# Two-layer block with delta rule, experts, attention and FFN: beta turned, inversion by columns, products of constants in TensorE's waits, weights loaded ahead

## Chip, cores and metric

The kernel is one program on one NeuronCore of a Trainium2 chip. Its time is the device time of one execution in microseconds. Before the change three runs took 1691.03 to 1692.84 us, median 1691.95. The profiled execution is a separate one: it took 1705.32 us, of which 1703.6 us lie between the first and the last instruction.

## What is computed

Input is x of 4 batches x 512 tokens x 256 channels in fp32. Four sublayers follow one another; each takes a normalised x and its own output is normalised and added to x.

```python
# 1. delta rule, 16 heads of 16
q, k = l2n(heads(h @ Wq)) * dh ** -0.5, l2n(heads(h @ Wk)); v = heads(silu(h @ Wv)); beta = sigmoid(h @ Wb)
def step(S, (qt, kt, vt, bt)):
    delta = (vt - kt @ S) * bt
    S = S + outer(kt, delta)
    return S, qt @ S
o = rms_norm_per_head(scan(step, 0, ...)) @ Wo
# 2. experts: softmax over 64 experts, best 6 of each token, expert e: silu(x @ g) * (x @ v) @ o, plus a shared one
# 3. causal attention, 16 heads of 16, rotary positions
# 4. FFN: g = silu(x @ w_gate) * (x @ w_up), the 2 largest of every 4 kept, then @ w_down
```

## The kernel before

The program is a row of stages. Every stage is one function (`phase_...`) that opens a block in which each engine has its own instruction list, in order, tied to the others by semaphores. At the end of the stage its semaphores are cleared and all five engines meet at a barrier, SyncE among them (L117). Nothing of the next stage starts before. `pipeline` (L135) writes an engine's list: a few peeled steps, a loop of the unrolled body, and the tail; `Fori` loops branch back once per body. 

The delta rule works in chunks of C = 16 tokens: 32 chunks of each batch; a chunk index n covers 8 groups g (4 batches x 2 head groups) of 128 partitions (8 heads x 16).

- `phase_delta_project` (dp): projections, one tile of 128 tokens at a time, 16 tiles. `kvb` holds k, v, beta and a zero, 34 floats per head (KVW). SyncE loads the weights in this stage; TensorE waits for them first.
- `phase_delta_layout` (dl): scales q and k by their norms (VectorE), transposes them (TensorE, four transposes a tile), ScalarE and VectorE copy them to `kqt`. VectorE takes tiles in pairs. GpSimd copies scaled k back to `kvb`. SyncE stores `kvb` to DRAM in four pieces and waits for the stores.
- `phase_delta_scores` (ds): SyncE loads the 34 floats back as `mkv`, laid out by chunk, in 64 transfers (L484) and waits for them. Beside it, for each chunk, VectorE expands k into a block diagonal `kbd` (L461), TensorE makes k k' and k q' with 32 products of 32x32 (L529; 64 records, fp32 goes in two passes), and VectorE takes them into `att` and `mkv` (L505, L507). At the end VectorE multiplies all of `att` by beta, which came with `mkv` (L513).
- `phase_delta_invert` (di): inverts 256 unit triangular 16x16 matrices per partition group. `att` is transposed on TensorE, copied to `au`; then VectorE makes row i of the inverse from all rows above it: a product (L614) and a reduction (L617), 15 times. The result is transposed back and multiplied by beta (L622).
- `phase_delta_wy` (dw, the W stage): per chunk, W (L699) and X (L708), again 32 products each, between copies by ScalarE and expansions by GpSimd and VectorE. Unrolled by four chunks.
- `phase_delta_chain` (dc) runs over the chunks in order, `phase_delta_out` (do) projects.

`phase_update` adds the normalised result to x and takes statistics; it has no work for SyncE or TensorE. `phase_attention` (at) goes through 16 token tiles n, t = n mod 4 being the place in the batch; tile t has t+1 blocks of keys. A tile is four groups of four heads. Order: t = 3, 2, 1, 0 of batch 0, then of batch 1, and so on. Its instruction lists are written out without loops: scores of group k, values of group k-4, exponents of k-2. TensorE waits there first for the output weights. `phase_ffn` (ff) likewise waits for 3 MB of weights that it loads itself.

## Time and profile before

| | |
|---|---|
| median of three runs | 1691.95 us |
| profiled execution | 1705.32 us |
| its span | 1703.6 us |
| TensorE busy | 1266.4 us (74%) |
| VectorE busy | 900.2 us (53%) |
| ScalarE busy | 567.1 us (33%) |
| GpSimd busy | 608.1 us (36%) |
| granted TensorE clock, mean | 0.825 |

Engines are PE (TensorE matmuls), PEld (its weight loads), DVE (VectorE), ACT (ScalarE), POOL (GpSimd) and SP (SyncE, which here only issues transfers). In a row on a stretch stand its bounds and length, then for each engine busy time and count, the granted clock, the DMA share and GB/s. The busy share is a mean over stages of different kinds, so the stretches have to be looked at one by one. A row in order of time gives the start, the time taken and, in brackets, how long the engine was idle before it and what released it. `L117` or `PEq` as releaser stands for the barrier between stages. `x64` counts instructions merged in the row. The chain that ended last covers 14 us of the final stage only.

### The profile page before, as it was taken

What the parts mean: (1) busy time and instruction counts of PE and PEld (TensorE: products, weight loads), DVE (VectorE), ACT (ScalarE), POOL (GpSimd) and SP (SyncE); (2) the same over time, 40 slices, a digit from 0 to 9 for tenths busy, and PEclk for the clock granted to TensorE, in tenths of its full rate; (3) what the DMA queues carried; (4) which work ended last, traced back from release to release, by engine and by line L of the source; (5) the groups of instructions that cost most, each with busy time, mean ns of one, the idle gap of its engine ahead of it and who ended that gap; (6) DMA issues with size and microseconds to landing.
All of it is one profiled execution on the core that took longest, in us unless ns stands there. A gap on an engine that the chain in (4) does not pass through costs nothing. (4 is left out here: it accounts for less than half of the span.)

```text
span 1703.6 us, 50838 instructions
## 1 busy us (share of the span) xinstructions
PE 1266.4 (74%) x17045; PEld 900.3 (53%) x17046; DVE 900.2 (53%) x3040; ACT 567.1 (33%) x1477; POOL 608.1 (36%) x668
## 2 busy tenths in 40 slices
PE   4755105887544839999999992496999999289994
PEld 2445104775332317777777771264666756156663
DVE  3464595645889004454444444644455544366664
ACT  3521001433431103333333330342443435333333
POOL 0010101364137735666666662451111111134443
PEclk9955555998756959999999996695988969599997
DMA  2079700000013769999998666000000000100001
GB/s 79 0 127 65 130 0 3 0 1 6 1 59 133 255 207 277 241 230 236 231 233 197 108 101 172 20 1 7 2 1 2 2 1 2 74 1 0 0 0 49
DMA packets 120954, 138.70 MB, mean 81 GB/s; under 512 B 43680, under 2 KB 105504, under 8 KB 120608
## 3 DMA queue, kind: packets, MB, share of 16 engines
q1 hardware_dynamic: 67920, 78.75, 19.2%
q0 software_dynamic: 27648, 34.21, 12.1%
q10 hardware_dynamic: 25296, 24.59, 4.9%
q8 instruction: 51, 0.84, 0.2%
q14 instruction: 39, 0.32, 0.1%
HBM read 140.88 MB, written 56.38 MB: 116 GB/s over the span
## 5 line engine op out<-in xcount | busy, mean ns | idle before, releaser
L1319 POOL DMA_INDIRECT sum_dram<-ex_y,ex_idx x160 | 249.2, 1558 | 162.0 <-DVE ex_y L1438 105.5
L1379 PE MATMUL ex_p_gv<-ex_w,ex_xt 128*128 x640 | 217.3, 462 | 0.0
L1390 PE MATMUL ex_p_y<-ex_w,ex_ht 128*128 x640 | 164.1, 379 | 0.0
L1433 DVE TENSOR_TENSOR ex_h<-ex_sg,ex_p_gv 128x176 f32<-128x176 f32 x160 | 54.1, 338 | 183.6 <-ACT ex_sg L1412 183.6
L1390 PEld LDWEIGHTS ex_p_y<-ex_w,ex_ht 128*128 128x128 f32 x640 | 121.4, 190 | 41.6
L1770 ACT ACTIVATE at_pt<-at_p_r 128x1024 f32<-128x1024 f32 (+3 forms) x128 | 90.0, 704 | 133.2 <-PE at_p_r L1846 127.7
L1723 POOL TENSOR_SCALAR_AFFINE_SELECT at_pt<-at_pt 128x512 f32<-128x512 f32 x64 | 40.8, 637 | 252.6 <-ACT at_pt L1770 252.6
L1379 PEld LDWEIGHTS ex_p_gv<-ex_w,ex_xt 128*128 128x128 f32 x640 | 109.9, 192 | 34.5 <-issue 0.9
L1846 PE MATMUL at_p_r<-at_q,ad_kt 32*128 32x128 f32 x1280 | 123.6, 330 | 3.2 <-DVE ad_qa L1742 3.0
L1735 DVE TENSOR_REDUCE at_off<-at_p_r 128x2 f32<-128x768 f32 (+2 forms) x96 | 66.1, 689 | 97.5 <-PE at_p_r L1815 97.2
L1846 PEld LDWEIGHTS at_p_r<-at_q,ad_kt 32*128 32x128 f32 x1280 | 97.6, 220 | 28.8 <-issue 17.7
L1149 POOL DMA_INDIRECT xs_dram<-ro_rows,ro_posu x96 | 93.7, 976 | 49.2 <-issue 27.5
L1417 ACT ACTIVATE ex_ht<-ex_p_h 128x256 f32<-128x256 f32 x160 | 61.5, 384 | 124.6 <-PE ex_p_h L1356 124.6
L1412 ACT ACTIVATE ex_sg<-ex_p_gv 128x176 f32<-128x176 f32 x160 | 50.8, 318 | 116.7 <-PE ex_p_gv L1379 116.7
L1438 DVE TENSOR_SCALAR ex_y<-ex_p_y,ex_score 128x256 f32<-128x256 f32 x160 | 77.3, 483 | 17.0 <-PE ex_p_y L1390 11.0
L1815 PE MATMUL at_p_r<-ad_kt,ad_qt 32*128 32x384 f32 (+3 forms) x512 | 71.0, 579 | 16.7 <-DVE ad_qa L1742 9.9
L1362 PE MATMUL ex_p_x<-cst,ex_xs 128*128 128x128 f32 x320 | 61.9, 276 | 28.7 <-DMA ex_xs<-xs_dram 28.7
L1407 ACT ACTIVATE ex_xt<-ex_p_x 128x256 f32<-128x256 f32 x160 | 60.4, 378 | 29.9 <-issue 29.0
L461 POOL TENSOR_TENSOR dw_tbd<-att,cst 128x256 f32<-128x256 f32 x32 | 24.1, 755 | 118.0 <-PEq L690 72.7
L1995 POOL TENSOR_TENSOR ff_ef<-ff_cm 128x512 bf16<-128x512 bf16 x16 | 18.4, 1152 | 123.5 <-DVE ff_cm L1967 123.5
L2069 PE MATMUL ff_p_g<-ff_wgu,ff_xt 128*128 128x512 f32 x128 | 62.3, 610 | 0.0
L1742 DVE CUSTOM_DVE_ANT_0 at_junk<-at_p_r,cst,at_off 128x128 bf16<-128x128 f32 x192 | 59.8, 349 | 3.4
(264 smaller groups left out, 2677.0 us busy)
## 6 DMA issues: line engine op xcount, KB each, us to landing
ex_w<-in_w_x SPq DMA_DIRECT2D x160, 608.0 KB
ex_xs<-xs_dram ACTq DMA_DIRECT2D x160, 134.5 KB, 4.0
xs_dram<-zeros SPq DMA_DIRECT2D x65, 134.5 KB, 3.1
kvb_dram<-kvb SPq DMA_DIRECT2D x4, 1088.0 KB
mkv<-kvb_dram SPq DMA_DIRECT2D x64, 68.0 KB
sum_dram<-zeros SPq DMA_DIRECT2D x8, 538.0 KB, 5.2
cb_more<-sum_dram SPq DMA_DIRECT2D x8, 512.0 KB
sum_dram<-ex_y,ex_idx POOLq DMA_INDIRECT x160
```

The costliest lines, as they stand in the source:

```text
L1149: pool.indirect_dma_start(xs_dram, bass.IndirectOffsetOnAxis(posu[:, n, k:k + 1], 0), rows[:, n, :], None).then_inc(sent, 16)
L1319: pool.indirect_dma_start(sum_dram[k % NS], bass.IndirectOffsetOnAxis(idx[k % YB][:, 0:1], 0), y[k % YB][:, :], None, compute_op=ALU.add). ...
L1362: last = pe.transpose(p_x[k % 2][:, c * P:(c + 1) * P], xs[:, k % NB, c * P:(c + 1) * P], st.c("ident"))
L1379: last = pe.matmul(p_gv[k % 2][:, 0:2 * FE], xt[:, k % 2, c, :], w_[:, ds(w, 1), c * 2 * FE:(c + 1) * 2 * FE].rearrange("p o f -> p (o f)" ...
L1390: last = pe.matmul(p_y[k % 2][:, 0:D], ht[:, k % 2, c, :], w_[:, ds(w, 1), own].rearrange("p o f -> p (o f)"), start=c == 0, stop=c == KF - 1)
L1417: act.activation(ht[:, k % 2], p_h[k % 2][:, 0:KF * P].rearrange("p (c t) -> p c t", c=KF), ACT.Copy).then_inc(ht_ok, 1)
L1438: dve.tensor_scalar(y[k][:, :], p_y[k % 2][:, 0:D], score[:, k, :], None, ALU.mult).then_inc(y_ok, 1)
L1735: dve.tensor_reduce(off[:, k % 2, 2 * half:2 * half + 2], bank[:, :, 0:t * P], AX.X, ALU.max).then_inc(off_ok, 1)
L1770: act.activation(pt[:, i % PB, 2 * half:2 * half + 2, 0:(t + 1) * P], turned_bank(i, half)[:, :, 0:(t + 1) * P], ACT.Exp).then_inc(exp_ok, 1)
L1815: last = pe.matmul(score_bank(i, half)[:, j, 0:(t + 1) * P], ad.qt[own, m, n * P:(n + 1) * P], ad.kt[own, m, b * L:b * L + (t + 1) * P], s ...
L1846: last = pe.matmul(bank[:, j, c * P:(c + 1) * P], ad.kt[own, m, lo:lo + P], q1[own, i % QB, :], start=True, stop=True)
L2069: last = pe.matmul(bank[:, :], xt[:, u, c, :], wgu[:, c, m, j * 512:(j + 1) * 512], start=c == 0, stop=c == KD - 1)
```

## The change

1. **Beta turned.** Beta no longer travels with k and v. It stays in a tile of its own. In the layout stage GpSimd spreads it over 16 columns, TensorE turns it with two small products a tile, and ScalarE copies it twice (plus and minus) to `rates`. KVW is 32. In scores the mask of `att` is replaced by a multiplication with minus beta; the multiplication of the whole `att` goes.
2. **The loads of `mkv`** move from the scores block to the end of the layout block, behind the stores. They are waited for in the W stage.
3. **Inversion by columns.** Column m is multiplied into all rows below and added there. Blocks of four finished rows are transposed back while later columns run.
4. **Products of constants** (`keep_busy`): 4 per chunk in scores, 7 per chunk in the W stage, each a bf16 product 128x128x128 of two constant tiles into an unused part of a bank, behind the wait that frees the bank and before the waits for the operands. 64 of them stand at the start of attention.
5. **Weights ahead.** Seven weight loads go one stage up, into blocks in which SyncE had nothing to do (the load stage, chain, the three updates). The waits stand where the weights are used.
6. **Order of attention**: all t = 3 tiles first, then t = 2, 1, 0.

```diff
-KVW = 2 * DH + 2
+KVW = 2 * DH
...
+    def load(self, sp):
+        whole = self.tile[tuple(slice(None) for _ in self.tile.shape)]
+        sp.dma_start(whole, self.source).then_inc(self.ld, 16)
...
-def phase_update(nc, st, y, tag):
+def phase_update(nc, st, y, tag, ahead):
...
+        @block.sync
+        def _(sp):
+            for w in ahead:
+                w.load(sp)
...
-                dve.tensor_scalar(kvb[:, ds(n, 1), :, 2 * DH], th[:, k % 2, :], 0.5, 0.5,
+                dve.tensor_scalar(beta[:, ds(n, 1), :].rearrange("p o h -> p (o h)"), th[:, k % 2, :], 0.5, 0.5,
                                   ALU.mult, ALU.add).then_inc(b_out, 1)
...
+                    pe.wait_ge(bx_ok, n + 1)
+                    for hg in range(HG):
+                        last = pe.matmul(p_b[:, b * HG + hg, ds(tb * CT, CT)], bx[:, u, hg * HP:(hg + 1) * HP, :],
+                                         st.c("heads"), start=True, stop=True)
+                    last.then_inc(bt_ps, 1)
...
+            act.wait_ge(bt_ps, NT + 2)
+            for k, sign in enumerate((1.0, -1.0)):
+                act.activation(rates[:, k].rearrange("p (c g) -> p c g", g=G), p_b[:, :, :].rearrange("p g c -> p c g"),
+                               ACT.Copy, scale=sign * DH ** 0.5).then_inc(rate_ok, 1)
...
+                    pool.wait_ge(bt_ps, n + 1)
+                    pool.tensor_tensor(bx[:, u], beta[:, ds(t, 1), :].rearrange("p o h -> p (o h)").unsqueeze(2)
+                                       .to_broadcast([P, H, C]),
+                                       st.c("eye16").unsqueeze(1).to_broadcast([P, H, C]), ALU.mult).then_inc(bx_ok, 1)
...
             sp.wait_ge(st_d, 16 * TB)
+            back = kvb_dram.rearrange("(b c j) (g h) w -> h j c b g w", b=B, j=C, g=HG)
+            for h in range(HP):
+                for b in range(B):
+                    for hg in range(HG):
+                        sp.dma_start(mkv[h * C:(h + 1) * C, :, b * HG + hg, C:C + KVW],
+                                     back[h, :, :, b, hg, :]).then_inc(mkv_ld, 16)
...
+def keep_busy(st, pe, bank, count):
+
+    for _ in range(count):
+        pe.matmul(bank, st.cb[:, 0, :], st.cb[:, 2, :], start=True, stop=True)
...
-            rows = kvb_dram.rearrange("(b c j) (g h) w -> h j c b g w", b=B, j=C, g=HG)
-            for h in range(HP):
-                for b in range(B):
-                    for hg in range(HG):
-                        sp.dma_start(mkv[h * C:(h + 1) * C, :, b * HG + hg, C:C + KVW],
-                                     rows[h, :, :, b, hg, :]).then_inc(ld_d, 16)
-            sp.wait_ge(ld_d, 16 * HP * G)
...
-                                  st.c("mask_a").unsqueeze(1).to_broadcast([P, G, C]), ALU.mult).then_inc(a_out, 1)
+                                  rates[:, 1, ds(G * n, G)].unsqueeze(2).to_broadcast([P, G, C]),
+                                  ALU.mult).then_inc(a_out, 1)
...
-            dve.wait_ge(a_out, NC_)
-            dve.wait_ge(ld_d, 16 * HP * G)
-            dve.tensor_tensor(att[:, :, :].rearrange("p j (c g) -> p j c g", g=G),
-                              att[:, :, :].rearrange("p j (c g) -> p j c g", g=G),
-                              mkv[:, :, :, C + 2 * DH].unsqueeze(1).to_broadcast([P, C, NC_, G]),
-                              ALU.mult).then_inc(scaled, 1)
...
             def scores(n, u):
+                pe.wait_ge(m_out, n + 1)
+                keep_busy(st, pe, p_s[u][:, 0, P:2 * P], 4)
                 pe.wait_ge(kbd_ok, n + 1)
                 pe.wait_ge(kq_ok, n + 1)
-                pe.wait_ge(m_out, n + 1)
...
-            pe.wait_ge(rows, C - 1)
             pe.wait_ge(one, C)
-            for half in range(2):
-                pe.wait_ge(out_a, (half + 1) * NB // 2)
-                pe.wait_ge(out_v, (half + 1) * NB // 2)
-                for ib in range(NB):
+            pe.wait_ge(out_a, NB)
+            pe.wait_ge(out_v, NB)
+            for ib in range(NB):
+                pe.wait_ge(rows, ib * JB + JB - 1)
+                for half in range(2):
...
-            for i in range(1, C):
-                terms = prod[:, :, 0:i, 0:i]
-                if i > 1:
-                    dve.wait_ge(rows, i - 1)
-                dve.tensor_tensor(terms, au[:, :, i, 0:i].unsqueeze(2).to_broadcast([P, HC, i, i]),
-                                  tt[:, 0:i, :, 0:i].rearrange("p m h j -> p h j m"), ALU.mult).then_inc(products, 1)
-                dve.wait_ge(products, i)
-                dve.tensor_reduce(tt[:, i, :, 0:i], terms, AX.X, ALU.add).then_inc(rows, 1)
+            for m in range(C - 1):
+                below = C - 1 - m
+                terms = prod[:, :, 0:below, 0:m + 1]
+                shape = [P, HC, below, m + 1]
+                if m > 0:
+                    dve.wait_ge(rows, m)
+                dve.tensor_tensor(terms, au[:, :, m + 1:C, m].unsqueeze(3).to_broadcast(shape),
+                                  tt[:, m, :, 0:m + 1].unsqueeze(2).to_broadcast(shape), ALU.mult).then_inc(products, 1)
+                dve.wait_ge(products, m + 1)
+                rest = tt[:, m + 1:C, :, 0:m + 1].rearrange("p i h j -> p h i j")
+                dve.tensor_tensor(rest, rest, terms, ALU.add).then_inc(rows, 1)
...
+            act.wait_ge(mkv_ld, 16 * HP * G)
...
             def w_part(n, u):
+                pe.wait_ge(wv_out, n + 1)
+                keep_busy(st, pe, p_w[:, 0, P:2 * P], 3)
...
             def x_part(n, u):
+                pe.wait_ge(i_out, n + 1)
+                keep_busy(st, pe, p_x[:, 0, P:2 * P], 4)
...
+    WARM = 64
...
-        order = [b * TB + t for b in range(B) for t in reversed(range(TB))]
+        order = [b * TB + t for t in reversed(range(TB)) for b in range(B)]
...
-            pe.wait_ge(w_ld, 16)
+            for _ in range(WARM):
+                pe.matmul(p_m[:, 0:P], st.cb[:, 0, :], st.cb[:, 2, :], start=True, stop=True)
...
-            sp.dma_start(wgu[:, :, :, :], wgu_in).then_inc(w_ld, 16)
-            sp.dma_start(wd[:, :, :], wd_in).then_inc(wd_ld, 16)
...
+        phase_update(nc, st, y, "up3", (wgu, wd))
```

SyncE's list from the layout stage to the inversion; `kvb_dram<-kvb` are the stores, `mkv<-kvb_dram` the loads, a branch ends or begins a block. Before:

```order
L440 UNCONDITIONAL_BRANCH
L444 DMA kvb_dram<-kvb 128x4x544 x4
L358 UNCONDITIONAL_BRANCH
L478 UNCONDITIONAL_BRANCH
L484 DMA mkv<-kvb_dram 16x32x34 x64
L468 UNCONDITIONAL_BRANCH
L553 UNCONDITIONAL_BRANCH
```

The same place after the change:

```order
L469 UNCONDITIONAL_BRANCH
L473 DMA kvb_dram<-kvb 128x4x512 x4
L481 DMA mkv<-kvb_dram 16x32x32 x64
L370 UNCONDITIONAL_BRANCH
L580 UNCONDITIONAL_BRANCH
```

The 64 loads now stand in the layout block (branch L370 ends it), and SyncE has no block in scores.

TensorE's list in scores and at the start of the inversion; `ds_p_s<-cst_bf` are products of constants. Before:

```order
L150 ISA
L529 MATMUL ds_p_s<-ds_kq,ds_kbd 32x32 x32
L524 REGISTER_ALU
L529 MATMUL ds_p_s<-ds_kq,ds_kbd 32x32 x32
L150 REGISTER_ALU
L150 COMPARE_AND_BRANCH
```

After, the same loop body of two chunks:

```order
L162 ISA
L496 MATMUL ds_p_s<-cst_bf 128x128 x4
L556 MATMUL ds_p_s<-ds_kq,ds_kbd 32x32 x32
L550 REGISTER_ALU
L496 MATMUL ds_p_s<-cst_bf 128x128 x4
L556 MATMUL ds_p_s<-ds_kq,ds_kbd 32x32 x32
L162 REGISTER_ALU
L162 COMPARE_AND_BRANCH
```

Four products of constants precede each chunk's 32 real ones, behind the branch of the loop.

## Rows read from the trace of the kernel before

**Rows 1.** Busy us (count) of PE, PEld, DVE, ACT, POOL; PEclk; DMA; by stage

```profile
74.10:113.50 39.40, 15.70 (x64) 11.43 (x64) 24.87 (x67) 9.04 (x34) 6.73 (x16) 0.53 0.30 113
113.50:155.60 42.10, 34.34 (x2048) 32.61 (x2048) 26.78 (x96) 13.23 (x32) 0.00 (x0) 0.50 1.53 65
193.00:269.80 76.80, 11.29 (x64) 10.84 (x64) 71.14 (x42) 4.02 (x4) 4.33 (x17) 0.57 0.16 62
269.80:346.40 76.60, 53.13 (x4096) 48.55 (x4096) 42.74 (x99) 29.15 (x100) 24.94 (x34) 0.77 0.01 2
1156.40:1457.00 300.60, 281.29 (x3296) 187.74 (x3296) 152.83 (x655) 121.90 (x240) 40.77 (x64) 0.82 0.01 3
```

**Rows 2.** Order of time, 105 to 193 us: start, us, engine, line [idle <-releaser]

```profile
108.46 0.36 SPq L444 DMA_DIRECT2D kvb_dram<-kvb  x1
113.51 65.44 SPq L484 DMA_DIRECT2D mkv<-kvb_dram  x64
...
113.51 2.98 SPq L484 DMA_DIRECT2D mkv<-kvb_dram  x6
...
113.68 0.76 DVE L461 TENSOR_TENSOR ds_kbd<-kqt,cst 128x256 f32<-128x256 f32 x2 [3.56 <-PEq L520]
...
184.43 7.84 DVE L513 TENSOR_TENSOR att<-att,mkv 128x4096 f32<-128x4096 f32 x1 [28.84 <-DMA mkv<-kvb_dram]
```

**Rows 3.** A GpSimd group of the page; router's products in order of time

```profile
L461 POOL TENSOR_TENSOR dw_tbd<-att,cst 128x256 f32<-128x256 f32 x32 | 24.1, 755 | 118.0 <-PEq L690 72.7
...
478.70 0.95 PE L1169 MATMUL ro_p_l<-ro_wr,ro_xt 128*128 128x64 f32 x4
```

**Rows 4.** TensorE in scores; bf16 products of the router (min/median/max ns)

```profile
121.81 2.17 PE L529 MATMUL ds_p_s<-ds_kq,ds_kbd 32*32 32x32 f32 x128 [0.43 <-DVE ds_kbd L461]
...
L1176 PEld LDWEIGHTS ro_p_r<-ro_cum,cst_bf x16: 102/105/257, 484.8 to 539.2; 128*128 128x128 bf16 x16
L1176 PE MATMUL ro_p_r<-ro_cum,cst_bf x16: 209/212/261, 485.0 to 539.2; 128*128 128x64 bf16 x16
```

**Rows 5.** TensorE in the W stage, order of time: first pass, then later

```profile
291.76 0.33 PE L708 MATMUL dw_p_x<-dw_mk,dw_wkd 32*32 32x32 f32 x6 [1.81 <-issue]
...
308.38 0.74 PE L699 MATMUL dw_p_w<-dw_mk,dw_tbd 32*32 32x32 f32 x64 [0.51 <-issue]
...
314.16 0.74 PE L708 MATMUL dw_p_x<-dw_mk,dw_wkd 32*32 32x32 f32 x64 [0.28 <-DVE xt L683]
315.34 0.74 PE L699 MATMUL dw_p_w<-dw_mk,dw_tbd 32*32 32x32 f32 x64 [0.43 <-issue]
```

**Rows 6.** VectorE groups by line (us, mean ns), inversion and combine stage

```profile
L614 DVE TENSOR_TENSOR di_prod<-di_au,di_tt 128x16 f32<-128x16 f32 (+14 forms) x15 | 36.1, 2407 | 0.6
L617 DVE TENSOR_REDUCE di_tt<-di_prod 128x16 f32<-128x16 f32 (+14 forms) x15 | 23.0, 1532 | 0.5
...
L622 DVE TENSOR_TENSOR att<-di_bank,mkv x8: 1098/1099/1107, 260.7 to 267.8; 128x512 f32<-128x512 f32 x8
...
L1494 DVE TENSOR_TENSOR y_first<-y_first,cb_more 128x1024 f32<-128x1024 f32 x8 | 9.8, 1225 | 19.8 <-DMA cb_more<-sum_dram 18.5 <-issue 1.2
```

**Rows 7.** TensorE's first work in four stages, order of time

```profile
22.06 1.12 PE L313 MATMUL dp_p_t<-cst,dp_xn 128*128 128x128 f32 x4 [22.06 <-DMA w_qkvb<-in_w_dp]
...
413.28 1.22 PE L904 MATMUL do_p_ms<-do_sq,cst 128*128 128x512 f32 x1 [4.41 <-DMA do_onw<-in_onw]
...
1159.03 1.24 PE L1815 MATMUL at_p_r<-ad_kt,ad_qt 32*128 32x512 f32 x4 [6.80 <-DMA at_wo<-in_wo_a]
...
1485.41 0.66 PE L2060 MATMUL ff_p_t<-cst,ff_xn 128*128 128x128 f32 x2 [28.19 <-DMA ff_wd<-in_w_down]
```

**Rows 8.** Stretches of attention as in Rows 1; the last lists TensorE alone

```profile
1166.40:1194.30 27.90, 25.05 (x217) 18.00 (x213) 14.39 (x50) 8.21 (x11) 1.91 (x3) 0.50 0.00 1
...
1237.20:1240.60 3.40, 2.05 (x23) 1.00 0.00 0
1240.60:1244.00 3.40, 3.40 (x28) 0.51 0.00 0
```

More of the change, by code:

```diff
@@ L320, in project @@
                 for c in range(KD):
[L321 removed]
+                    pe.matmul(p_qk[k % 2][:, :], xt[:, k % 2, c, :], wall.tile[:, c, 0:2 * D], start=c == 0, stop=c == KD - 1)
                 for c in range(KD):
[L323 removed]
+                    last = pe.matmul(p_vb[k % 2][:, 0:VB], xt[:, k % 2, c, :], wall.tile[:, c, 2 * D:W],
                                      start=c == 0, stop=c == KD - 1)
@@ L712, in _, with phase_delta_chain @@
             pipeline(pe, NC_, 4, (0, w_part), (1, x_part))
-def phase_delta_chain(nc, st, mkv, xt, ot):
+def phase_delta_chain(nc, st, mkv, xt, ot, ahead):
     N = 2 * DH + C
@@ L739, in phase_delta_chain, with _ @@
         block = ctx.enter_context(nc.Block())
+        @block.sync
+        def _(sp):
+            for w in ahead:
+                w.load(sp)
         @block.gpsimd
@@ L910, in project @@
                     for g in range(HG):
-                        last = pe.matmul(p_y[t][:, 0:D], on[:, u, g, t * P:(t + 1) * P], wo[:, g, :],
+                        last = pe.matmul(p_y[t][:, 0:D], on[:, u, g, t * P:(t + 1) * P], wo.tile[:, g, :],
                                          start=g == 0, stop=g == HG - 1)
@@ L1168, in logits @@
                 for c in range(KD):
-                    last = pe.matmul(p_l[u % 2][:, 0:NE], xt[:, u % 2, c, :], wr[:, c, :], start=c == 0, stop=c == KD - 1)
+                    last = pe.matmul(p_l[u % 2][:, 0:NE], xt[:, u % 2, c, :], wr.tile[:, c, :], start=c == 0, stop=c == KD - 1)
                 last.then_inc(l_ps, 1)
@@ L1207, in output @@
                         lo = KD * 2 * FE + c * D
-                        last = pe.matmul(p_t[t % 2][:, 0:2, :], h[0:m, c, t * P:(t + 1) * P], ws[0:m, lo:lo + D],
+                        last = pe.matmul(p_t[t % 2][:, 0:2, :], h[0:m, c, t * P:(t + 1) * P], ws.tile[0:m, lo:lo + D],
                                          start=c == 0, stop=c == KF - 1)
@@ L1632, in qkv_part @@
                 for c in range(KD):
-                    pe.matmul(p_qk[k % 2][:, :], xt[:, k % 2, c, :], w[:, c, 0:2 * D], start=c == 0, stop=c == KD - 1)
+                    pe.matmul(p_qk[k % 2][:, :], xt[:, k % 2, c, :], w.tile[:, c, 0:2 * D], start=c == 0, stop=c == KD - 1)
                 for c in range(KD):
-                    last = pe.matmul(p_v[k % 2][:, 0:D], xt[:, k % 2, c, :], w[:, c, 2 * D:3 * D],
+                    last = pe.matmul(p_v[k % 2][:, 0:D], xt[:, k % 2, c, :], w.tile[:, c, 2 * D:3 * D],
                                      start=c == 0, stop=c == KD - 1)
@@ L1895, in _, with phase_ffn @@
                     for g in range(HG):
-                        last = pe.matmul(p_m[:, 0:D], on[:, g, :], wo[:, g, :], start=g == 0, stop=g == HG - 1)
+                        last = pe.matmul(p_m[:, 0:D], on[:, g, :], wo.tile[:, g, :], start=g == 0, stop=g == HG - 1)
                     last.then_inc(y_ps, 1)
-def phase_ffn(nc, st, wgu_in, wd_in, y):
+def phase_ffn(nc, st, wgu, wd, y):
     FQ = FF // 4
@@ L2068, in gu_part @@
                         for c in range(KD):
-                            last = pe.matmul(bank[:, :], xt[:, u, c, :], wgu[:, c, m, j * 512:(j + 1) * 512],
+                            last = pe.matmul(bank[:, :], xt[:, u, c, :], wgu.tile[:, c, m, j * 512:(j + 1) * 512],
                                              start=c == 0, stop=c == KD - 1)
@@ L2083, in y_part @@
                 pe.wait_ge(ht_ok, 2 * n + 4)
+                pe.wait_ge(wd.ld, 16)
                 pe.wait_ge(y_ok, n + 1)
                 for c in range(FF // P):
-                    last = pe.matmul(p_y[:, 0:D], ht[:, u, c, :], wd[:, c, :], start=c == 0, stop=c == FF // P - 1)
+                    last = pe.matmul(p_y[:, 0:D], ht[:, u, c, :], wd.tile[:, c, :], start=c == 0, stop=c == FF // P - 1)
                 last.then_inc(y_ps, 1)
@@ L2161, in build @@
                 ot = att[:, :, :].rearrange("p a b -> p (a b)").rearrange("p (g b l) -> p g b l", g=HG, b=B)
-                phase_delta_chain(nc, st, mkv, xt, ot)
-            y = sb(until_dispatch, "y_first", [P, NT, D])
-            phase_delta_out(nc, st, ot, wo_d, onw, y)
-            phase_update(nc, st, y, "up1")
+                phase_delta_chain(nc, st, mkv, xt, ot, (wo, gain))
+            wr = Weights(nc, until_dispatch, "router", [P, KD, NE], w_r)
+            ws = Weights(nc, until_dispatch, "shared", [P, WX], w_x[NE])
```

158 lines of the change are left out of this document (69 added, 89 removed).

## The prediction

> **What bounds the kernel now.** I read the page first: no engine is busy more than 74% of the span, and the chain that ended last covers only the closing normalisation, so it names no single bound. The program is a row of stages with a barrier of all engines between them, so the second view is the table of busy time by stage [rows 1]: each stage has its own limit, and the sum is made stage by stage. The changed ones are these. In the layout stage (74.1 to 113.5 us) VectorE and TensorE hand work to each other at the low TensorE clock (0.53 in the table; 1.0 is 2.4 GHz, 0.5 is 1.2 GHz). In scores (113.5 to 155.6) TensorE is busy 34 of 42 us at 0.50. From 155.6 to 193 nothing computes except one VectorE multiplication: the profile says that it waited 28.8 us for the transfer of `mkv` and then took 7.84 us [rows 2]. The inversion is VectorE's: 71 of 76.8 us. The W stage takes 76.6 us, of which TensorE works 53. In attention (1156.4 to 1457) TensorE is busy 281 of 301 us at a mean clock of 0.82.
>
> **Transfer of `mkv`, and what it is moved past.** SyncE issues the 64 loads from 113.5 to 178.9 us, 65.4 us without a gap [rows 2]. The first six take 2.98 us, 0.5 us each, the other 58 62.5 us, 1.08 each: the queue is full and SyncE stands in its own issue. Today it does so beside scores. The change puts the 64 issues at the end of the layout block, behind the wait for the fourth store, and SyncE reaches the barrier after that block only when the last is issued. The barrier does hold the others for SyncE: the last store is issued at 108.46 us and scores start at 113.68 us, 3.56 us after VectorE ran dry. So I expect all compute engines to stand still for the 64 issues. Price: the rows give 65.4 us. Rows of 128 bytes instead of 136 should be no dearer. I take 60, bounds 32 (64 times 0.5, only the issue) and 70. As the wait of 28.8 us and the multiplication of 7.84 us go, scores may start some 66 us later and the inversion only some 32 us later.
>
> A page has a rule on this: the Trainium skill, "DMA: Bandwidth & Descriptors", section "How a descriptor splits into AXI transactions", says that a piece not starting on a 256-byte boundary is fetched from the boundary below, so 128-byte rows at 128-byte steps cost fewer beats than 136-byte rows. By its beats (8.25 against 6 on average, plus 3 fixed) the issues would take about 52 us, 8 us less than the sum has. No row here shows 128-byte pieces.
>
> **Layout stage.** Each of 16 token tiles gains one GpSimd multiplication of 256 elements (0.76 us) and two small fp32 products on TensorE ahead of its four transposes. VectorE takes tiles in pairs and waits for the transposes of both, and the second tile's products stand between the two: two products of two passes each, for which the nearest row is the router's, four passes over 64 columns in 0.95 us [rows 3]. With 8 columns I take 0.9: 8 x 0.9 = 7.2 us. GpSimd's extra work slows VectorE a little: **+8.5**, bounds +3 (the products almost free) and +14.
>
> **Scores.** Four products of bf16 constants per chunk. A pair of chunks takes 2.60 us: TensorE works 2.17 at half clock and waits 0.43, until VectorE has expanded k [rows 4]. The constants of the first chunk fall in this gap; those of the second stand between real products. The trace has no 128x128x128 bf16 product. The nearest rows are bf16 weight loads of 0.105 us and matmuls over 64 columns of 0.212 us, which overlap [rows 4]; one then costs between 0.05 us (128 columns at the full clock) and 0.21. I take 0.11 at the low clock, 0.07 at the high one. If the clock rises, the products of a pair fall from 2.17 to about 1.5 us (128 such products take 2.17 us at 0.50, 64 of the W stage 0.74 us at 1.0, [rows 5]), and the pair is 1.5 + 0.56 + 0.43 = 2.5. No gain, no loss. With some chunks at the low clock first: 44 us for the stage instead of 41.9, bounds 36 and 67.
>
> **So far:** start of scores 113.7 - 1.7 (start-up, below) + 8.5 + 60 - 0.5 (the store's landing is waited for either way) = 180.0; + 44 + 0.7 for the barrier = 224.7; the inversion started at 193.0. **+31.7.**
>
> **Inversion by columns.** Today 15 products of i x i x 16 elements (36.1 us) and 15 reductions (23.0 us) [rows 6]. New: 15 products and 15 additions of 16(15-m)(m+1) elements, 10,880 elements each way instead of 19,840. A contiguous fp32 addition of 1024 elements takes 1.225 us, the smallest product here (16 elements) 0.19 us: 1.04 ns an element and 0.16 us fixed. Thus 21,760 x 1.04 ns = 22.7, 30 x 0.19 with its gap = 5.7, and about 2 for jumps between rows 1 KB apart: 30.5 us instead of 60.1. At the old product's 1.70 ns an element ((36.1 - 15 x 0.16) / 19,840) it is 42.7; those operands were read at a step of 1 KB, the new ones in runs. The transposes back run beside the columns but for the last block; the eight closing multiplications, 1.10 us each, read a dense tile, 0.69 by the same rate: 5.6 instead of 9.4 us. Before and behind them nothing moves. **-33.4**, bounds -36 and -21.
>
> **W stage.** Seven constants per chunk. From 269.8 to 302.3 us TensorE stalls 1.8 us or so after every 126 products, with "issue" as the reason, and only in the first pass over the code [rows 5]: I read that as its code coming in. 56 products more in it: +2. Then, at the full clock, four chunks take 6.96 us (308.38 to 315.34), 1.74 each, 1.50 of it TensorE's work (6.96 less two waits of 0.28 and one of 0.43, over four) and 0.11 a chunk for the loop's branch, which comes ahead of the constants and can't be filled. 1.50 + 7 x 0.07 + 0.11 = 2.1: about +0.36 for 25 chunks, **+9, with the first pass +11**, bounds 0 and +36. Here the waits to be filled are mere 0.28 us per two chunks, and the clock is already up: this is the part that costs.
>
> One rule speaks against this part: the Trainium skill, "TensorE: Matmul & The Clock Gate", section "The mechanism" of its part on packing, says that a weight load runs beside a matmul only in another row group; a constant's load uses all rows. Then each costs load plus matmul. The router's bf16 pairs lie closer than that (a load beside the matmul before it), so I give it little weight.
>
> **Weights loaded ahead** [rows 7]. First projection: TensorE starts at 22.06 us, VectorE's first tile is there at 20.6, and a memset of 0.27 goes: -1.7. Delta output: 413.3, input at 411.3: -1.9. Router: -0.4. Attention projection: 0, since its first input comes only at 1089.1, beside a GpSimd memset. FFN: TensorE waits until 1485.4 for 3 MB, its input is there at 1476.1: -9.3, hidden under the 17 us of the update. Without the first (counted above): **-11.6**.
>
> **Attention.** 64 constants ahead: 1156.4 + 5.5 against 1159.0 is +3, less 1 for faster first scores: +2. The order goes from 3,2,1,0 per batch to all of tile 3 first. The four blocks of tile 3 take 110.4 us together, the first of them 27.9 at 0.50 [rows 8]. Where tile 3 follows on tile 0 TensorE was busy 2.05 of 3.4 us and then the clock was granted at 0.51; by the means it was low for some 10 to 27 us. Against the share of low clock a block of four groups takes about 20.8 + 8 x share: 5.2 us a group high, 7.2 low. One such fall instead of four: 16 x 5.2 = 83, plus 25 us at the low clock costing 7, plus fill = 94: -16; with the constants **-14**, bounds -24 and +8.
>
> **Sum:** 31.7 - 33.4 + 11 - 11.6 - 14 = **-16.3**. The profiled execution took 1705.3 (span 1703.6); the median of the runs is 1691.95, 13.4 less. 1705.3 - 16.3 - 13.4 = 1675.6, say **1675 us**.
>
> **Rivals.** (a) *The issues do not hold the barrier.* For it: six go at 0.5 us. Against: they lie without a gap for 65 us and SyncE works in order. Then scores start near 120 and the sum is 60 us lower: **1615**. (b) *The constants cost more than they free (slower).* The clock stays at 0.50 in scores and W: pairs 2.17 + 0.43 + 0.88 = 3.5, scores 56 (+12); W chunks 1.94 + 0.11 + 0.77 = 2.8, +27 instead of +9: 1675 + 30 = **1705**; if each costs load plus matmul as well, 1734. It decides once the constants' bill passes 20 us over the forecast. For it: they never fill the branch; against: W rises by itself at 305 us. By the page's rule, with a doubled price at the high clock (0.12), W +9 more and scores +1: **1685**. (c) *Attention stays at the low clock through sixteen groups of tile 3*, 16 x 7.2 = 115 instead of 94: **1696**, at the edge of no change. For it: 27 us in a row at 0.5 in the fourth block; against: it came back each time. (d) *128-byte pieces fly*: 45 us for the 64: **1660**.
>
> **Chances:** forecast 0.50 (its own range 1660 to 1692), (a) 0.08, (b) 0.14, the page's rule 0.06, (c) 0.14, (d) 0.08. Range for 8 in 10: **1648 to 1707**; it leaves out (a) and the worst of (b). A difference under 0.2% (3.4 us) is no change. Faster: 0.43 + 0.08 (a) + 0.08 (d) + 0.04 (page's rule) + 0.03 (c) = 0.66; within: 0.13, half of it (c); slower: 0.21.
>
> **What the new profile would show.** SyncE's 64 issues inside the layout stage and every compute engine idle beside them until the last; if they run beside scores, (a). No multiplication of 4096 elements, no wait for `mkv`. Additions of `di_tt` of 1 to 1.1 ns an element, 31 us for the columns. Granted clock of scores above 0.8, W chunks near 2.1 us. TensorE in the FFN 2 us behind the barrier. One stretch at 0.5 in attention, in its first third. The forecast is wrong if scores start before 150 us, if W takes under 77 us, or if attention takes over 300 us.

## The result, and the profile after

The changed kernel takes 1645.79 us (median of four runs, 1642.45 to 1647.45), the kernel before, on the same chip, 1692.17 (four runs, 1691.03 to 1692.84): ratio 0.9724, 95% interval 0.9707 to 0.9741. The forecast was 1675 with a range of 1648 to 1707. The sign was right; the gain, 46.4 us, is nearly three times the forecast's 17, and the time lies 2 us below the range. The prediction was wrong in size. An execution more than 1.5% above the fastest of the same kernel counts in no median and no ratio of this document.

The profiled execution after took 1647.45 us (span 1645.7), 1.7 above its median; the one before stood 13.2 above (13.4 above the 1691.95 of the forecast). So the two profiles differ by 57.9 us. The table sums them up stage by stage, from the start of a stage to the start of the next (the starts are first instructions of the compute engines):

| stage | before | after | difference | forecast |
|---|---|---|---|---|
| load and projection | 74.0 | 72.8 | -1.3 | -1.7 |
| layout and, after, the 64 issues | 39.4 | 104.1 | +64.6 | +68.0 |
| scores and, before, the wait for mkv | 79.5 | 40.7 | -38.8 | -34.6 |
| inversion | 76.7 | 39.3 | -37.4 | -33.4 |
| W stage | 75.5 | 83.6 | +8.1 | +11 |
| delta output | 48.9 | 45.4 | -3.5 | -1.9 |
| attention | 303.8 | 262.2 | -41.7 | -14 |
| FFN | 214.8 | 205.9 | -8.9 | -9.3 |
| everything else | 790.9 | 791.8 | +0.9 | -0.4 |

Stretches of the changed kernel in order: scores, inversion, W stage, attention, columns as in [rows 1].

```profile
176.80:216.60 39.80, 35.17 (x2176) 29.13 (x2176) 27.95 (x96) 13.22 (x32) 0.00 (x0) 0.93 0.12 5
217.50:256.40 38.90, 11.53 (x64) 9.75 (x64) 36.32 (x42) 3.72 (x4) 4.36 (x17) 0.58 0.32 122
256.80:340.00 83.20, 72.19 (x4320) 59.99 (x4320) 41.63 (x96) 28.21 (x96) 24.08 (x32) 0.83 0.01 2
1149.00:1410.20 261.20, 247.79 (x3360) 169.42 (x3360) 154.65 (x672) 122.28 (x241) 40.60 (x64) 0.97 0.01 2
```

The clock of scores went from 0.50 to 0.93, and that of attention from 0.82 to 0.97, where TensorE's busy time fell by 33.5 us although it had 64 more products.

The transfer of `mkv` in the changed kernel, SyncE and VectorE in order of time:

```profile
118.11 57.86 SPq L481 DMA_DIRECT2D mkv<-kvb_dram  x64
177.03 0.76 DVE L502 TENSOR_TENSOR ds_kbd<-kqt,cst 128x256 f32<-128x256 f32 x2 [60.89 <-PEq L546]
```

SyncE issues for 57.9 us; VectorE's first instruction of scores comes 1.1 us behind the last issue and had waited 60.9 us at the barrier. These lines answer to those of [rows 2], where the same issues ran beside scores.

The inversion's groups (in extract), and TensorE in a steady part of scores (two chunks) and of the W stage (a chunk, the start of the next, and the start of the one four chunks on, in extract):

```profile
L647 DVE TENSOR_TENSOR di_tt<-di_tt,di_prod 128x240 f32<-128x240 f32 (+7 forms) x15 | 14.0, 931 | 0.5
L643 DVE TENSOR_TENSOR di_prod<-di_au,di_tt 128x240 f32<-128x240 f32 (+7 forms) x15 | 13.9, 926 | 0.6
...
L651 DVE TENSOR_TENSOR att<-di_bank,rates 128x512 f32<-128x512 f32 x8 | 4.9, 682 | 0.0
```

```profile
192.89 0.39 PE L496 MATMUL ds_p_s<-cst_bf 128*128 128x128 bf16 x4 [0.21 <-issue]
193.21 0.75 PE L556 MATMUL ds_p_s<-ds_kq,ds_kbd 32*32 32x32 f32 x64
193.90 0.40 PE L496 MATMUL ds_p_s<-cst_bf 128*128 128x128 bf16 x4
194.22 0.75 PE L556 MATMUL ds_p_s<-ds_kq,ds_kbd 32*32 32x32 f32 x64
195.19 0.39 PE L496 MATMUL ds_p_s<-cst_bf 128*128 128x128 bf16 x4 [0.21 <-issue]
...
305.08 0.34 PE L496 MATMUL dw_p_w<-cst_bf 128*128 128x128 bf16 x3 [0.22 <-issue]
305.35 0.75 PE L731 MATMUL dw_p_w<-dw_mk,dw_tbd 32*32 32x32 f32 x64
306.03 0.40 PE L496 MATMUL dw_p_x<-cst_bf 128*128 128x128 bf16 x4
306.36 0.75 PE L741 MATMUL dw_p_x<-dw_mk,dw_wkd 32*32 32x32 f32 x64
307.04 0.34 PE L496 MATMUL dw_p_w<-cst_bf 128*128 128x128 bf16 x3
...
313.24 0.34 PE L496 MATMUL dw_p_w<-cst_bf 128*128 128x128 bf16 x3 [0.22 <-issue]
```

The 30 instructions of the columns take 28.9 us with their gaps, against 60.1 before, and a closing multiplication 0.68 us against 1.10 [rows 6]. A pair of chunks in scores takes 195.19 - 192.89 = 2.30 us (2.60 in [rows 4]); four constants take 0.32 of it (193.21 - 192.89), 0.08 each at the high clock. Four chunks of W take 313.24 - 305.08 = 8.16, 2.04 each, against 1.74 in [rows 5].

TensorE at the start of attention and of the FFN in the changed kernel, answering to [rows 7]:

```profile
1149.10 5.08 PE L1817 MATMUL at_p_m<-cst_bf 128*128 128x128 bf16 x64 [4.17 <-PEq L129]
...
1427.16 0.69 PE L2064 MATMUL ff_p_t<-cst,ff_xn 128*128 128x128 f32 x2 [19.36 <-DVE ff_xn L1956]
```

The FFN's first product now waits for VectorE and no longer for the weights, and comes 1.8 us behind the start of the stage. The 64 constants of attention take 5.1 us.

### The profile page after: what moved, and what is told of

It reads as the page before. It is cut to its first block and busy times, and to the rows that moved or that the text cites. A ratio compares the mean times of both kernels' runs of the same rounds, so it can differ in the third digit from the quotient of the medians.

```text
span 1645.7 us, 51829 instructions
## 1 busy us (share of the span) xinstructions
PE 1261.4 (77%) x17525; PEld 901.1 (55%) x17526; DVE 862.6 (52%) x3038; ACT 567.5 (34%) x1479; POOL 618.8 (38%) x684
## 3 DMA queue, kind: packets, MB, share of 16 engines
q1 hardware_dynamic: 67920, 78.22, 19.5%
## 5 line engine op out<-in xcount | busy, mean ns | idle before, releaser
L1414 PEld LDWEIGHTS ex_p_y<-ex_w,ex_ht 128*128 128x128 f32 x640 | 121.4, 190 | 41.6
L1735 POOL TENSOR_SCALAR_AFFINE_SELECT at_pt<-at_pt 128x512 f32<-128x512 f32 x64 | 40.6, 634 | 213.6 <-ACT at_pt L1782 213.6
L1859 PE MATMUL at_p_r<-at_q,ad_kt 32*128 32x128 f32 x1280 | 107.5, 295 | 0.2 <-ACT at_pt L1782 0.2
L1859 PEld LDWEIGHTS at_p_r<-at_q,ad_kt 32*128 32x128 f32 x1280 | 83.4, 190 | 22.4 <-issue 14.9
L1386 PE MATMUL ex_p_x<-cst,ex_xs 128*128 128x128 f32 x320 | 61.9, 276 | 30.2 <-DMA ex_xs<-xs_dram 30.2
L496 PE MATMUL ds_p_s<-cst_bf 128*128 128x128 bf16 x128 | 13.4, 231 | 65.1 <-PEq L547 61.9
L2074 PE MATMUL ff_p_g<-w_gate_up,ff_xt 128*128 128x512 f32 x128 | 62.4, 611 | 0.0
L1828 PE MATMUL at_p_r<-ad_kt,ad_qt 32*128 32x512 f32 (+3 forms) x512 | 56.7, 500 | 6.4 <-DVE ad_qa L1754 6.1
L2001 POOL TENSOR_TENSOR ff_ef<-ff_cm 128x512 bf16<-128x512 bf16 x16 | 18.4, 1151 | 114.6 <-DVE ff_cm L1973 114.6
```

What stands on the lines that cost most here:

```text
L1386: last = pe.transpose(p_x[k % 2][:, c * P:(c + 1) * P], xs[:, k % NB, c * P:(c + 1) * P], st.c("ident"))
L1414: last = pe.matmul(p_y[k % 2][:, 0:D], ht[:, k % 2, c, :], w_[:, ds(w, 1), own].rearrange("p o f -> p (o f)"), start=c == 0, stop=c == KF - 1)
L1859: last = pe.matmul(bank[:, j, c * P:(c + 1) * P], ad.kt[own, m, lo:lo + P], q1[own, i % QB, :], start=True, stop=True)
L2074: last = pe.matmul(bank[:, :], xt[:, u, c, :], wgu.tile[:, c, m, j * 512:(j + 1) * 512], start=c == 0, stop=c == KD - 1)
```

## The experiments

Two questions were open: why attention gained three times what was forecast, and what each part is worth in medians, the 57.9 us between the two profiles being more than the 46.4 between the medians. The median of the kernel before was 1691.8, 1694.5 and 1694.9 us in the three series. Where no other kernel is named, a run is compared with the changed one (1645.8), whose ratio to the kernel before was 0.9724. It was timed with the kernel before at 1692.2, so a difference of 3 us in the second and third series can be one of the series; there the ratio is given too. Lengths of attention are here from its first to its last instruction: 261.2 us in the changed kernel, 303.2 before.

**Old order of attention, constants kept.**

```diff
-        order = [b * TB + t for t in reversed(range(TB)) for b in range(B)]
+        order = [b * TB + t for b in range(B) for t in reversed(range(TB))]
```

> The changed kernel with attention in the order of the kernel before (t = 3, 2, 1, 0 of each batch), the 64 constants at its start kept. Attention takes 262 us in the changed kernel, 304 before. Theory 1, the order brought it (tile 3 no longer follows on tile 0, where the clock fell): attention comes back to 295 to 305 us, falls of the clock at three places, time 1680 to 1688 us. Theory 2, the constants brought it (a high clock from the start that is then held): attention stays under 270 us, 1650 us. By the working of my forecast (order -16, constants +2): 1662 us.

Measured: 1664.24 us (1655.28 to 1676.51), +18.4; attention 276.9 us in the profiled execution, the fastest of the four. Neither theory's number came; the third figure, by the working of the forecast, came within 3 us. The order is worth about 18 us here (21 by the ratios), not 40. The runs are spread over 21 us, those of the changed kernel over 5.

**New order, constants of attention left out.**

```diff
-    WARM = 64
+    WARM = 0
```

> The changed kernel without the 64 products of constants at the start of attention, its new order kept. Theory 1 (the order alone): the first block of tile 3 at 0.50 takes up to 28 us instead of 21.8, the start is 3 to 5 us earlier: attention 260 to 266 us, time within 4 us of 1646. Theory 2 (the constants hold the clock up): the clock stays at 0.50 for tile 3, attention 290 us or more, 1675 us.

Measured: 1640.84 us (1636.92 to 1650.11), -5; attention 257.4 us. The constants are not needed for the gain of attention.

**Both of these edits together.**

> The changed kernel with the old order of attention and without its 64 constants: attention as in the kernel before. Measured so far: new order 1646 with and 1641 without constants, old order 1664 with them. If the constants only add 4 to 5 us whatever the order, this is 1659 us and attention near 272 to 290. If attention in the kernel before was as slow in its median execution as in the profiled one (304 us), this is 1646 + 41 = 1687. If the profiled execution of the kernel before, 13 us over its median, had its extra time in attention (290 us in the median), this is about 1676, and the constants gain some 12 us in the old order.

Measured: 1667.97 us (1653.70 to 1675.04), ratio 0.9802 (0.9746 to 0.9857), between the first and the third figure expected. So the constants change little in either order (-3.7 in the old, +5.0 in the new), less than the spread of the runs in the old order; by the ratios they cost 8 us in the old order and 4 in the new, both within the intervals. The order without them is worth 27 us by the medians and 17 by the ratios (0.9802 against 0.9701). The profiled execution was one more, of 1682.34 us, with attention at 300.7 us: its clock rose 41 us into the stage and fell again for 10, 17 and 27 us, as in the first profile of the kernel before.

**The kernel before, profiled again**, twice.

> The kernel before, unchanged, profiled a second time. If the profiled execution of 1705.3 us lies above the median of 1692 because of where the clock fell in attention, this one shows another pattern: an execution near 1692 us has attention near 290 instead of 304 us and all other stages the same within 2 us. If the surplus lies in a transfer or in the loads of mkv, attention is again 302 to 305 us.

> The kernel before, unchanged, profiled a third time: attention took 303.2 and 274.8 us in the two executions seen, with falls of the clock at four and at one of the places where tile 3 follows on tile 0. If that is a matter of the single execution, this one lies between or at one of them, and the rest of its stages agree with the first within 2 us, save for the wait for mkv.

Measured: the second profiled execution took 1684.99 us, the third 1706.91. Attention whole in the second (first line) and in the third (second line):

```profile
1163.90:1438.80 274.90, 252.65 (x3296) 169.14 (x3296) 154.39 (x672) 122.20 (x241) 40.60 (x64) 0.92 0.01 3
```

```profile
1161.20:1461.40 300.20, 277.84 (x3296) 184.94 (x3296) 154.42 (x672) 122.22 (x241) 40.59 (x64) 0.84 0.01 3
```

The same instructions took 303, 275 and 300 us in three executions, at a mean clock of 0.82, 0.92 and 0.84. In the first the granted clock was at 0.5 until 43 us into the stage and fell again in each of the three later blocks of tile 3, for 10, 17 and 27 us; in the second until 22 us into the stage, and then in one of them, for 10 us. The first execution, from which the forecast was made, showed one of the patterns with much low clock. The wait for `mkv` also moves between executions: VectorE waited for it 28.8, 36.9 and 30.4 us, the 64 issues taking 65.4, 72.8 and 66.9.

The second execution shows a whole batch (tiles 3, 2, 1, 0) at the high clock. Its four blocks, bounded by the first transpose of a query of each tile:

```profile
1236.10:1256.00 19.90, 18.11 (x245) 12.15 (x243) 14.13 (x50) 8.92 (x15) 2.54 (x4) 1.00 0.01 2
1256.00:1272.90 16.90, 16.78 (x261) 12.06 (x259) 10.18 (x44) 8.84 (x15) 2.54 (x4) 1.00 0.01 2
1272.90:1286.40 13.50, 13.35 (x197) 9.44 (x195) 7.34 (x43) 7.13 (x15) 2.54 (x4) 1.00 0.01 2
1286.40:1298.90 12.50, 11.60 (x132) 6.74 (x130) 6.52 (x30) 5.32 (x15) 2.54 (x4) 1.00 0.01 2
```

The same four kinds of block in the changed kernel, each from the middle of its row of equal tiles:

```profile
1220.40:1240.10 19.70, 19.60 (x304) 14.08 (x302) 12.78 (x44) 10.12 (x15) 2.54 (x4) 1.00 0.01 2
1274.30:1291.20 16.90, 16.77 (x241) 11.49 (x239) 11.31 (x44) 8.41 (x15) 2.54 (x4) 1.00 0.01 2
1335.00:1348.50 13.50, 13.28 (x177) 8.80 (x175) 9.06 (x44) 6.71 (x15) 2.54 (x4) 1.00 0.01 2
1381.90:1391.70 9.80, 9.61 (x113) 6.13 (x111) 4.63 (x36) 5.00 (x15) 2.54 (x4) 1.00 0.01 2
```

All eight are at the full clock, and still the old order needs 62.8 us for a batch and the new one 59.9. The lists of groups overlap, so that values of the tile before lie beside scores of the next. Where tile 3 follows on tile 0 TensorE has too little beside tile 3's scores and waits for VectorE: 18.11 of 19.9 us busy, and 11.60 of 12.5 in the block of tile 0, against 19.60 of 19.7 and 9.61 of 9.8. Who was waited for in such a block of tile 3, here in the run with the old order and the constants (us in total, times, longest):

```profile
PE at_p_r L1828 <- DVE ad_qa L1754: 1.1, 2, 0.7
PE at_p_r L1859 <- DVE ad_qa L1754: 0.7, 1, 0.7
```

The changed kernel shows no such wait in its blocks of tile 3 from 1181.8 to 1240.1 us. The difference is 2.9 us a batch at the same clock, 2.3 of it idle time of TensorE.

**The kernel before with the new order alone** (the first diff of this section reversed, on the kernel before).

> The kernel before with the new order of attention and nothing else. Theory, the order saves 10 us of waits between tile 0 and tile 3 in every execution, and the falls of the clock there, 0 to 30 us by execution: attention 257 to 262 us, time 1692 - 28 = 1664 us, and its runs lie closer together (within 10 us) than those of the kernel before (1688 to 1723). By the forecast's own number for the order (-16): 1676. If the gain needs the other changes, 1685 or more.

Measured: 1672.77 us, ratio 0.9865 (0.9830 to 0.9899), 22 us less than the kernel before. Attention:

```profile
1159.70:1427.20 267.50, 251.59 (x3296) 169.66 (x3296) 154.68 (x672) 122.30 (x241) 40.60 (x64) 0.92 0.01 3
```

The clock was at 0.5 for its first 37 us, later only once and for 3.4 us. The 28 us of the theory were 6 too many; in the profiled execution attention was 5.5 us longer than the theory had it at the most, with the clock late to rise. The four runs lie within 2.5 us of one another, but that alone does not show a narrow spread: four runs of the kernel before lay within 1.8 us when the change was first timed, and those of the new order without constants are spread over 13. What every profile shows is the falls: over all runs of this document, five profiled executions with the old order lost the clock again in the blocks where tile 3 follows on tile 0, for 10 to 55 us in all, while nine with the new order, once the clock had risen for good, lost it for 3.4 us at most before their last 3 us.

**Constants of scores left out.**

```diff
-                keep_busy(st, pe, p_s[u][:, 0, P:2 * P], 4)
```

> The changed kernel without the four products of constants per chunk in scores; those of the W stage and of attention stay. In the changed kernel the stage computes for 39.8 us at a mean clock of 0.93, in the kernel before for 42.1 at 0.50. Theory 1, the constants are what lifts the clock: it stays at 0.50 and the stage goes back to about 42 us, time +2, 1648 us. Theory 2, the clock would rise without them: then the pair falls below 2.3 us and the stage to about 35, time -5, 1641 us.

Measured: 1650.13 us, +4.3, but a ratio of 0.9722 (0.9664 to 0.9779), so the times alone show no loss. Scores and inversion without them:

```profile
176.70:217.60 40.90, 33.19 (x2048) 31.12 (x2048) 27.71 (x96) 13.22 (x32) 0.00 (x0) 0.50 0.10 4
218.50:260.10 41.60, 14.24 (x64) 12.46 (x64) 36.77 (x42) 4.17 (x4) 4.34 (x17) 0.54 0.30 114
```

Theory 1 holds: with the clock at 0.50 throughout, the constants are what lifts it. By the stages their gain is 1.1 us in scores and 2.7 in the inversion behind, which grew from 39.3 to 42.0 us: its first 32 transposes run at the clock that scores leaves behind and took 6.4 us instead of 3.7. The later ones run at 0.5 in both kernels (0.43 us each).

**Constants of the W stage left out.**

```diff
-                keep_busy(st, pe, p_w[:, 0, P:2 * P], 3)
-                keep_busy(st, pe, p_x[:, 0, P:2 * P], 4)
```

> The changed kernel without the seven products of constants per chunk in the W stage. A chunk takes 2.04 us in the changed kernel at the high clock, 1.74 in the kernel before. Theory 1, they only cost there (the clock rises by itself): the stage falls from 83.6 to about 75.5 us, time -8, 1638 us. Theory 2, they hold the clock up: the clock rises later than 35 us into the stage and the stage stays over 81 us, no change within 3 us of 1646.

Measured: 1640.60 us (1638.54 to 1644.58), -5.2, ratio 0.9668 (0.9612 to 0.9723); the stage, start to start, 75.6 us instead of 83.6. Its row, to be laid beside the third of the changed kernel above:

```profile
256.00:331.30 75.30, 52.66 (x4096) 47.73 (x4096) 41.00 (x96) 28.20 (x96) 24.13 (x32) 0.79 0.01 2
```

The clock rose for good 33.8 us into the stage, with the constants 35.0. They buy nothing there.

**The loads moved back beside scores**, with the wait left in the W stage (`load_mkv` is the three loops of the diff of the change, over the heads given; in extract, the loops leave the layout block):

```diff
 def phase_delta_scores(...):
+        @block.sync
+        def _(sp):
+            load_mkv(sp, kvb_dram, mkv, mkv_ld, range(HP))
```

> The changed kernel with the 64 loads of mkv issued by SyncE in the scores block, from its start, and waited for in the W stage as before this edit. In the changed kernel they took 57.9 us at the end of the layout block (118.1 to 176.0) with every compute engine idle. Theory 1, SyncE holds the barrier by its issues: scores start at about 118, compute of scores ends near 158 (40 us), SyncE issues for 58 us and now holds the barrier behind scores for the 18 us left; the inversion starts near 177 instead of 217.5: -40 us, about 1606 us. Theory 2, the pace of 0.90 us a load (against 1.02 in the kernel before) came from idle engines and not from rows of 128 instead of 136 bytes: then the 64 take about 65 us beside scores, the gain is 33 us, about 1613 us. Rival, the stores have to land first and the wait merely moves: no gain, 1646 us.

Measured: 1605.52 us (1602.43 to 1609.31), -40.3. The issues:

```profile
118.79 50.73 SPq L484 DMA_DIRECT2D mkv<-kvb_dram  x64
```

Theory 1 holds in its mechanism: SyncE's last issue ends at 169.5 and the inversion starts at 170.9, behind it and not behind scores. Scores' own work ends at 158.1, so SyncE now holds the barrier for 11 us, where 18 were expected. The issues took 50.7 us here and not 57.9, so that between the two profiles the gain is 45.0 us (1645.7 to 1600.7 us of span); the medians lie 40.3 apart. Theory 2 falls: beside working engines the issues were no slower.

**The loads split, 32 beside scores and 32 beside the inversion.**

```diff
 def phase_delta_scores(...):
+            load_mkv(sp, kvb_dram, mkv, mkv_ld, range(4))
 def phase_delta_invert(...):
+            load_mkv(sp, kvb_dram, mkv, mkv_ld, range(4, HP))
             w = zeros.shape[1]
```

> As the previous one, but SyncE issues 32 of the 64 loads in the scores block and 32 in the inversion block, ahead of its zero stores (10 to 12 us of issues). Theory 1: 32 loads take 29 us beside 40 us of scores, the other 32 take 29 us and the zero stores 12, together 41 beside 39 us of inversion; the barrier is held for about 2 us once: -56 us, about 1590 us. Theory 2 (pace 1.02): 33 us beside scores, 45 beside the inversion: the barrier behind the inversion is held 6 us: about 1594 us. Rival, the transfers that run beside the work slow VectorE or ScalarE in the inversion: its stage grows beyond 45 us and the time is over 1600 us.

Measured: 1591.88 us (1588.60 to 1592.86), -53.9, ratio to the kernel before 0.9393 (0.9335 to 0.9451). SyncE from scores to the inversion:

```profile
118.47 67.94 SPq L484 DMA_DIRECT2D mkv<-kvb_dram  x64
186.45 1.19 SPq L591 DMA_DIRECT2D xs_dram<-zeros  x1
```

The row merges both halves: the first 32 are issued up to 145 us, the others from 159.0, the start of the inversion, to 186.4. Scores take 40.6 us, the inversion 39.3 with transfers beside it, no more than in the changed kernel (40.7 and 39.3): no engine is slowed. This is the same change without the 58 us in which nothing computes.

**The split, without the constants of W and attention; then also without those of scores** (the diffs above, together).

> The changed kernel with the loads of mkv split over the scores and inversion blocks, without the seven constants per chunk in the W stage and without the 64 at the start of attention; those in scores stay. If the single results add up: 1591.9 (split) - 8 (W, by its stage) - 4 (attention starts earlier) = 1580 us. If the split turns out to need the longer W stage (transfers that end late and are waited for in W), the W stage starts its work later and it is over 1585 us.

> The previous kernel without the constants in scores too. Without them the changed kernel lost 1.0 us in scores and 2.7 us in the inversion, whose transposes then ran at the low clock: 1580 + 4 = 1584 us. Rival: that difference was a matter of where the clock's changes fell and these constants are worth nothing: within 2 us of the previous kernel.

Measured: 1584.49 us (1580.28 to 1589.11), ratio 0.9338 (0.9300 to 0.9375), and 1585.69 (1578.04 to 1590.70). The first beats both kernels, by 110 and 61 us. It came 4 us short of the sum. The profiled execution, 4.6 us above the median, points at attention, which took 263 us there and not 257: the clock rose 34 us into it, against 19.5 in the run without constants above. The second came nearer to its rival: +1.2 us, less than the spread, though its stages show the inversion 2.0 us longer as before and the W stage 1.7 shorter. In this version the constants of scores are not shown to be worth anything.

## Why the forecast was wrong, step by step

Steps 1 to 6 compare the two profiles with the terms of the forecast.

1. **The issues hold the barrier: right.** 57.9 us against 60. The move sets 58 us of issue in the path, where the wait and the multiplication that go had taken 28.8 + 7.84. Beside scores and inversion it is the largest gain left. The 64 took 50.7 to 58.5 us in the seven executions seen with rows of 128 bytes at one go and 65.4 to 72.8 in four with 136. My step "rows of 128 bytes should be no dearer" missed a gain of about a fifth. The estimate by the rule on beats (the Trainium skill, "DMA: Bandwidth & Descriptors", "How a descriptor splits into AXI transactions") had been 52 us; the runs lie on its side. Its mean of 8.25 beats was a slip: over all starts that occur, rows of 136 bytes take 8.5, which gives 51. No run changed the width of the rows alone, so that it is the cause is not shown. Rival (d), 45 us, did not come.
2. **Layout +8.5: right**, +7.3 (VectorE ran dry 36.1 us after the stage's start before, 43.4 after). **Scores 44.7 with the barrier: 4 us too much**; the clock rose 6 us into the stage, and a pair takes 2.30 where I had 2.5. With issues and layout 2 and 1 us shorter as well, the inversion started 24.6 us later instead of 31.7.
3. **Inversion -33.4: right in its rates** (28.9 us for the columns against 30.5 forecast, 4.9 for the eight closing multiplications against 5.6), 4.0 us short in sum: 1.6 in the columns, 0.7 in the closing ones, and 1.5 since VectorE began the columns 4.9 us after the stage's start where it had begun them after 6.4. I had said that nothing moves ahead of them; but the first transposes ran at the high clock that scores now leaves behind, in 3.7 us instead of 5.2.
4. **W +11: right**, +8.1; a chunk 2.04 against 2.1. I had named it as the part that costs, and the run without the constants gives 8 us back in the stage.
5. **Weights ahead -11.6: right** in sum: -12.4 (-3.5 in the delta output, -8.9 in the FFN), beside -1.3 in the first projection for the -1.7 counted apart. In the delta output the clock was higher too (0.89 against 0.75), so not all of its 3.5 us need be the weights.
6. **Attention -14: this step failed.** It measured -41.7 between the two profiles. The mechanism, falls of the clock where tile 3 follows on tile 0, was right; the term was mis-sized. First, the blocks of tile 3 were put at 5.2 us a group at the high clock; the last twelve groups took 4.86, so 83 was 78. Second, 7 us for a low start and 4 for filling were added; the four blocks together took 79.8, so neither showed as more than 2. That makes 14 of the 28 us missed. Third, what the order does outside tile 3 was left out: three blocks of tile 0 went from 37.8 us together to 30.2, and the last block with the drain from 22.9 (at a clock of 0.69) to 18.5 (at 1.00). That is 12 us. By the blocks at the full clock shown above, some 12 of all 42 (2.9 a batch) come from the order at any clock; the rest is put down to the low clock.
7. **From the profiled execution to the median: failed too, the other way.** I took its surplus of 13.4 us as one that would stay. It was in part the very falls that the order removes; the surplus after is 1.7. This gave 11.7 us back: 41.6 missed in the sum, less 11.7, is the 30 by which 1675.6 is off.
8. **Over more executions the larger part of the miss lies outside attention.** The pair of profiles puts 28 of 41.6 us into attention, but the first profile of the kernel before is the longest in attention of its three and the shortest in all else. Everything but attention, from its start to that of the next stage, took 1399.8, 1407.9, 1404.4 and 1404.5 us in the four profiled executions with the other stages as before (the last with the new order), 1404.2 on average. In four with the other stages as changed (the changed kernel, then without its constants in attention, in the old order, and both) it took 1383.5, 1378.0, 1375.8 and 1378.9, 1379.1 on average. That is 25 us where the forecast had 2.3. Besides the terms of steps 2 to 5, the issues took 54.4 us on average where I had 60, and the wait for `mkv` that goes was 31.5 on average where the first profile had 28.8. Of the 46.4 us of the medians this leaves some 21 for attention, where I had 14; 22 for the order alone, measured on the kernel before, where I had 16, agrees. In medians, then, the 30 us are made up of 7 in attention, 6 in the issues, 4 in scores, 4 in the inversion, 3 in the W stage, 3 in the wait, and smaller ones.

The rivals: (a) fell at once, scores starting at 176.8. (b) went the other way in scores, where the clock rose; in the W stage the constants cost 8 us and not the 27 of that case. The price doubled by the rule on weight loads (0.12 us each at the high clock) fell as well: 0.08 was measured. (c) fell: in the new order the clock rose for good in the first 20 to 37 us of attention in every profiled execution and afterwards fell for 3.4 us at most. The signs named ahead came, the columns 2 us shorter than named; beside the first 3 us, the one stretch at 0.5 in attention (1158.8 to 1172.4) lay in its first tenth.

In medians, the order alone is worth 22 us on the kernel before; the other edits together, the 58 us of issues among them, bring the other 24 of the 46.

## What to carry to other kernels

A block that only issues transfers still holds the barrier behind it: before moving a load earlier, put the time of its issues beside the work of the block that it lands in, and split it until it fits. Before a forecast is made from one profile, ask whether its clock pattern is one of several; where it is, cost the parts at the clock that they would have anyway, and don't carry a surplus over that the change itself may remove. Here an order of unequal tiles that keeps equal ones together removed both the waits between engines and the thin stretches after which the clock fell.

## What the runs showed that was not expected

- One and the same program has executions 30 us apart: the kernel before took from 1675.8 us to 1707.8 in the second series, and attention, 275 to 303 us long by the granted clock, holds most of what three profiles show of it.
- The Trainium skill, "TensorE: Matmul & The Clock Gate", Part 1, calls the position of the rise variable between executions and the penalty of the ramp under 1% of a typical span. The variation is seen here. The 28 us between executions are 1.7% of 1692, and they are more than a ramp: the clock also fell again after its rise. And in [rows 8] TensorE was busy 25 of 27.9 us and was granted 0.50 all the while.
- 64 constants ahead of attention did lift the clock 3 to 6 us after the stage's start, but it fell again within 7 us; it rose for good 23 to 30 us in. Without them it did so 19.5, 34, 34 and 37 us in (new order). Attention took 261 to 264 us with them and 257 to 267 without: they cost 5.1 us and give back about as much.
- The pace of the 64 issues differs between executions of like kernels: 0.79, 0.84 and 0.90 us each on average in the three profiles with 50.7, 53.7 and 57.9 us for all. In each the first eight steps take 0.37 to 0.53 and the later ones mostly between 0.5 and 1.4, single ones up to 1.8 and 2.5. What makes one execution quicker stays open; it was not tried further.
